# Attention and product-key experts on one core: candidate sums on GpSimd, weights matmuls by quarters, other operand forms

## What was changed

In attention the carry is saved with a `tensor_reduce` (maximum over one column) in place of a `tensor_copy`; the epsilon of both layernorms is added on GpSimd in place of VectorE; and the inverse root of the head norm is left in PSUM, so that the multiplication on VectorE reads one operand from PSUM and one from SBUF. In the experts the candidate sums go from VectorE to GpSimd. The weights matmuls are issued in four quarters of 16 token pairs, where each PSUM bank holds one row half of a quarter, and not in eight groups where each bank holds both halves of 8 pairs; the second halves came one group later before. The similarity load comes ahead of the other loads in its queue. The constant that folds tokens into pairs follows the new order of tokens.

```diff
...
@@ -339,6 +340,7 @@
         def _(pool):
             nc.gpsimd.memset(w_low[:], 0.0).then_inc(s_const, 1)
             nc.gpsimd.memset(mhalf[:], -0.5)
+            nc.gpsimd.memset(eps4[:], LN_EPS)
             nc.gpsimd.memset(eps[:], LN_EPS)
             nc.gpsimd.memset(zero[:], 0.0)
             nc.gpsimd.memset(ones4[:], 1.0)
@@ -351,6 +353,8 @@
             def head_rstd(n):

                 pool.wait_ge(s_var, n + 1)
+                nc.gpsimd.tensor_tensor(veps[:], mv[:, :, 1], eps4[:], ALU.add)
+                pool.drain()
                 nc.gpsimd.tensor_tensor(rstd[:], veps[:], mhalf[:], ALU.pow)
                 pool.drain()
                 nc.gpsimd.tensor_tensor(mr[:], mv[:, :, 0], rstd[:], ALU.mult)
@@ -359,6 +363,8 @@

             def tail_rstd(n):
                 pool.wait_ge(s_var2, n + 1)
+                nc.gpsimd.tensor_tensor(veps2[:], mv2[:, :, 1], eps4[:], ALU.add)
+                pool.drain()
                 nc.gpsimd.tensor_tensor(rstd2[:], veps2[:], mhalf[:], ALU.pow)
                 pool.drain()
                 nc.gpsimd.tensor_tensor(mr2[:], mv2[:, :, 0], rstd2[:], ALU.mult)
@@ -500,7 +506,7 @@
                 act.wait_ge(s_ms, n + 1)
                 nc.scalar.activation(sq[:], pm[:].rearrange("p c t -> p (c t)"), ACT.Ln, bias=eps[:, 0:1]).then_inc(s_lns, 1)
                 act.wait_ge(s_lns, n + 1)
-                nc.scalar.activation(sq[:], sq[:], ACT.Exp, scale=-0.5).then_inc(s_rms, 1)
+                nc.scalar.activation(pm[:].rearrange("p c t -> p (c t)"), sq[:], ACT.Exp, scale=-0.5).then_inc(s_rms, 1)

             def tail_x2t(n):
                 if not none_before(n):
@@ -617,9 +623,8 @@
             def head_var(n):
                 dve.drain()
                 for s in range(SUB):
-                    nc.vector.bn_aggr(mv[:, s, :], st[:, s, :])
-                dve.drain()
-                nc.vector.tensor_scalar(veps[:], mv[:, :, 1], LN_EPS, None, ALU.add).then_inc(s_var, 1)
+                    i = nc.vector.bn_aggr(mv[:, s, :], st[:, s, :])
+                i.then_inc(s_var, 1)

             def head_low(n, b, c):

@@ -637,7 +642,7 @@
                 if g == 0:
                     dve.wait_ge(s_rms, n + 1)
                 ts = slice(g * TILE, (g + 1) * TILE)
-                nc.vector.tensor_tensor(og[:, ts], og[:, ts], sq[:, ts], ALU.mult).then_inc(s_ogn, 1)
+                nc.vector.tensor_tensor(og[:, ts], pm[:, g, :], og[:, ts], ALU.mult).then_inc(s_ogn, 1)

             def tail_x1(n, half):
                 if half == 0:
...
@@ -707,7 +711,8 @@
             def save_carry(n, b, j):
                 dve.wait_ge(s_scan, n * UNITS + 4 * j + 4)
                 u = 4 * j
-                nc.vector.tensor_copy(carry[b][:, u:u + 4], state[:, u % NS:u % NS + 4, TILE - 1]).then_inc(s_carry, 1)
+                nc.vector.tensor_reduce(carry[b][:, u:u + 4], state[:, u % NS:u % NS + 4, TILE - 1:TILE], AX.X,
+                                        ALU.max).then_inc(s_carry, 1)

             def heavy(n, b, tail, head, cov, stats):

@@ -1339,7 +1344,7 @@

         ps_s = ps("ps_s", [P, 512])
         ps_h = [ps(f"ps_h{i}", [P, 4, P]) for i in range(2)]
-        ps_a = [ps(f"ps_a{i}", [P, 2, 8, ELO]) for i in range(4)]
+        ps_a = [ps(f"ps_a{i}", [P, CP, ELO]) for i in range(4)]
         ps_o = ps("ps_o", [P, 512])

         s_xs = [sem(f"e_xs{i}") for i in range(2)]
...
@@ -1364,7 +1370,7 @@
         s_rtt = sem("e_rtt")
         s_uh = sem("e_uh")
         s_oc = sem("e_oc")
-        s_a = sem("e_a")
+        s_a = [sem(f"e_a{i}") for i in range(2)]
         s_g = sem("e_g")
         s_h = sem("e_h")
         s_gh = sem("e_gh")
@@ -1429,10 +1435,10 @@
             load_xs(3, 1)

             def period(m, it, i, first, left):
+                if left > 4:
+                    load_xs(m + 4, i)
                 if left > 2:
                     load_xt(m + 2, i)
-                if left > 4:
-                    load_xs(m + 4, i)
                 load_x1(m, i)
                 if not early(m):
                     store(m - 2, i)
@@ -1454,6 +1460,11 @@
                 pool.drain()
                 pairs(nc.gpsimd, code, ix[:], iy[:])
                 pool.drain().then_inc(s_dec, 1)
+
+            def sums(m):
+                pool.wait_ge(s_big, m + 1)
+                pairs(nc.gpsimd, cand, s8[:, 0:FH, :], s8[:, FH:QG, :])
+                pool.drain().then_inc(s_sum, 1)

             def lookup(m, half):
                 if half == 0:
...
@@ -1508,6 +1521,8 @@
                 if left > 2:
                     lookup(m + 2, 1)
                 low(m, i, 1, left)
+                if left > 3:
+                    sums(m + 3)
                 if left > 2:
                     routed(m + 2)
                 low(m, i, 2, left)
@@ -1649,35 +1664,18 @@
                                                 stop=c == EG - 1)
                 last.then_inc(s_h, 1)

-            def gate_row(j, n, b, part):
-
-                c, p = j // 2, j % 2 * 8 + n
-                rows = slice(b * FH * TOPK, (b + 1) * FH * TOPK)
-                return nc.tensor.matmul(ps_a[j % 4][:, b, n, :], uh[c][rows, p, :], vl[c][rows, part, p, :], start=part == 0,
-                                        stop=part == 1)
-
-            def weights(m, j):
-
-                if j % 2 == 0:
-                    pe.wait_ge(s_oc, NQ * m + j // 2 + 1)
-                reach(pe, s_g, m * AG + j - 3)
-                before = j > 0 or not (isinstance(m, int) and m == 0)
-                reach(pe, s_half, m * AG + j)
-                for n in range(8):
+            def weights(m, c):
+
+                pe.wait_ge(s_oc, NQ * m + c + 1)
+                reach(pe, s_g, m * AG + 2 * c - 2)
+                for p in range(CP):
                     for part in range(2):
-                        first_half = gate_row(j, n, 0, part)
-                        if before:
-                            last = gate_row((j - 1) % AG, n, 1, part)
-                first_half.then_inc(s_half, 1)
-                if before:
-                    last.then_inc(s_a, 1)
-
-            def weights_end():
-                pe.wait_ge(s_half, SUBTILES * AG)
-                for n in range(8):
-                    for part in range(2):
-                        last = gate_row(AG - 1, n, 1, part)
-                last.then_inc(s_a, 1)
+                        for b in range(2):
+                            rows = slice(b * FH * TOPK, (b + 1) * FH * TOPK)
+                            last = nc.tensor.matmul(ps_a[c % 2 * 2 + b][:, p, :], uh[c][rows, p, :], vl[c][rows, part, p, :],
+                                                    start=part == 0, stop=part == 1)
+                            if p == CP - 1 and part == 1:
+                                last.then_inc(s_a[b], 1)

             def combine(m, i, j):

@@ -1704,7 +1702,8 @@
                 if not early(m):
                     combine(m - 2, i, AG - 1)
                 for j in range(AG):
-                    weights(m, j)
+                    if j % 2 == 0:
+                        weights(m, j // 2)
                     if left > 1 and j == 3:
                         turn(m + 1, 2 * m + 9 if left > 4 else 2 * SUBTILES)
                     if left > 4:
@@ -1715,7 +1714,6 @@
                         combine(m - 1, 1 - i, j - 1)

             passes(pe, period)
-            weights_end()
             combine(SUBTILES - 2, 0, AG - 1)
             for j in range(AG):
                 combine(SUBTILES - 1, 1, j)
@@ -1727,14 +1725,12 @@
                 dve.wait_ge(s_ss, 2 * m + 2)
                 nc.vector.memset(held[:], 0.0)
                 for g in range(QG):
-                    nc.vector.max(s8[:, g, :], ss[i][:, g * KEYS:(g + 1) * KEYS])
-
-            def sums(m):
-                dve.drain()
-                pairs(nc.vector, cand, s8[:, 0:FH, :], s8[:, FH:QG, :])
+                    last = nc.vector.max(s8[:, g, :], ss[i][:, g * KEYS:(g + 1) * KEYS])
+                last.then_inc(s_big, 1)

             def indices(m, i, lo, hi):
                 if lo == 0:
+                    dve.drain()
                     reach(dve, s_dec, m)
                     nc.vector.memset(held_i[:], 0.0)
                 for g in range(lo, hi):
@@ -1743,6 +1739,8 @@
                     last.then_inc(s_simu, 1)

             def best(m):
+                dve.wait_ge(s_sum, m + 1)
+                nc.vector.memset(held[:], 0.0)
                 for h in range(FH):
                     nc.vector.max(top[:, h, :], cand[:, h, :])
                 dve.drain()
@@ -1792,7 +1790,8 @@

             def high_hot(m, c):
                 dve.wait_ge(s_rtt, NQ * m + c + 1)
-                reach(dve, s_a, (m - 1) * AG + 2 * c + 2)
+                for b in range(2):
+                    reach(dve, s_a[b], NQ * (m - 1) + c + 1)
                 nc.vector.tensor_tensor(split(uh[c][:]), whole(iota), along(c, 0, EHI), ALU.is_equal).then_inc(s_uh, 1)

             def low_hot(m, c):
```

(25 more changed lines are left out.)

## The program it belongs to

```python
def attn(x):                       # x: (2, 4096, 256), 16 heads of 16
    q, k, v = silu(x @ Wq), silu(x @ Wk), x @ Wv
    f, g = sigmoid(x @ Wf1 @ Wf2), sigmoid(x @ Wg1 @ Wg2)
    S = f[..., :, None] * S + k[..., :, None] * v[..., None, :]   # scan over 4096 tokens
    og = einsum('bhk,bhkv->bhv', q * D ** -0.5, S) * g
    og = og * rsqrt(mean(og * og, -1) + EPS)
    return (og * norm_weight) @ Wo
def ffn(x):
    q = batch_norm(x @ w_q)                                       # over all tokens
    sim = einsum('pbnhd,hkpd->pbnhk', q, keys)                    # 8 heads, 2 sides, 64 keys
    sx, ix = top_k(sim[0], 8); sy, iy = top_k(sim[1], 8)
    scores, pk = top_k(all sums sx + sy, 8)                       # 8 of 64 pairs
    h = softmax(scores) * gelu(x . down_embed[indices])           # 4096 experts
    return sum over experts of h * up_embed[indices]
x = x + attn(layernorm(x)); out = x + ffn(layernorm(x))
```

## The kernel as it stood

| | before |
|---|---|
| median of 3 runs | 3399.54 us (3397.66 to 3414.37) |
| profiled execution | 3400.24 us, span 3398.4 us |
| PE busy | 2977.8 us (88%) |
| DVE busy | 3066.4 us (90%) |
| ACT busy | 1615.6 us (48%) |
| POOL busy | 2208.6 us (65%) |

### Its profile

One profiled execution on the slowest core, in us unless ns is written; L12 is line 12 of the kernel. 1 busy time (PEld: TensorE's weight loads), 2 busy tenths in 40 slices (PEclk: granted clock), 3 DMA queues, 4 the chain that ended last, 5 costly groups with the idle time before them and its releaser, 6 DMA issues.

```text
span 3398.4 us, 105635 instructions
## 1 busy us (share of the span) xinstructions
PE 2977.8 (88%) x39299; PEld 2114.1 (62%) x39299; DVE 3066.4 (90%) x8653; ACT 1615.6 (48%) x2421; POOL 2208.6 (65%) x2608
## 2 busy tenths in 40 slices
PE   5888887888888756599999999999999999999999
PEld 2333343333433345378778777877878787787777
DVE  5999999999999845799999999999999999999995
ACT  3233433334333122355565556566556655655654
POOL 4888888888888800456566556656655665665664
PEclk8899999999999866699999999999999999999999
DMA  4332223232223120000000000000000000000000
GB/s 150 87 99 90 87 86 96 90 99 89 83 90 93 65 95 12 9 18 18 21 19 20 18 21 18 18 21 21 16 20 21 18 18 21 21 17 19 21 15 15
DMA packets 118571, 157.77 MB, mean 46 GB/s; under 512 B 15168, under 2 KB 82656, under 8 KB 117568
## 3 DMA queue, kind: packets, MB, share of 16 engines
q1 hardware_dynamic: 118208, 152.10, 14.6%
HBM read 105.92 MB, written 33.55 MB: 41 GB/s over the span
## 4 chain that ended last, share of the span: by engine, by line
PE 26%; DVE 20%; issue 6%; DVEq 4%; DMA 4%; SPq 0%; POOL 0%; POOLq 0%; ACT 0%
PE ps_a L1656 4%; PE ps_h L1646 4%; DMA exs<-x2t_dram 4%; PE ps_h L1648 3%; PE ps_h L1647 3%; DVE s L1730 3%; PE ps_s L1625 3%; DVE i L1741 3%; PE ps_o L1688 3%; PE ps_o L1690 3%; PE ps_o L1689 3%; DVE stage L1809 2%; DVE uh L1796 2%; DVE cand L66 2%; DVEq L1800 2%
## 5 line engine op out<-in xcount | busy, mean ns | idle before, releaser
L1493 POOL TENSOR_TENSOR gp<-stage,gp 128x512 f16<-128x512 f32 x512 | 596.4, 1170 | 695.5 <-DVE vl L1802 337.3
L398 POOL TENSOR_TENSOR prod<-state,q_s 128x512 f32<-128x512 f32 x512 | 657.5, 1290 | 128.1 <-DVE state L704 121.1
L1646 PE MATMUL ps_h<-ext,down_t 128*128 128x128 f16 x4096 | 726.6, 222 | 0.4 <-ACT stage L1555 0.4
L1648 PE MATMUL ps_h<-ext,down_t 128*128 128x128 f16 x4096 | 724.9, 221 | 0.0
L1647 PE MATMUL ps_h<-ext,down_t 128*128 128x128 f16 x4096 | 724.7, 221 | 0.0
L868 PE MATMUL o_ps<-prod,red 128*128 128x512 f32 x1024 | 571.2, 643 | 118.4 <-DVE og L633 115.3
L1564 ACT ACTIVATE gp<-stage 128x512 f16<-128x512 f32 x512 | 322.2, 629 | 662.8 <-DVE stage L1809 662.5
L1688 PE MATMUL ps_o<-up_s,gp 128*128 128x256 f16 x2048 | 559.0, 273 | 19.1 <-POOL gp L1493 19.0
L1690 PE MATMUL ps_o<-up_s,gp 128*128 128x256 f16 x2048 | 558.9, 273 | 0.0
L1689 PE MATMUL ps_o<-up_s,gp 128*128 128x256 f16 x2048 | 558.9, 273 | 0.0
L704 DVE TENSOR_TENSOR_SCAN state<-fb,carry,kv 128x512 f32<-128x512 f32 x320 | 402.8, 1269 | 44.7 <-ACT fb L491 36.9
(11 more groups left out here) (226 smaller groups left out, 5805.7 us busy)
## 6 DMA issues: line engine op xcount, KB each, us to landing
v_d<-v_dram SPq DMA_DIRECT2D x192, 256.0 KB
v_s<-v_p SPq DMA_DIRECT2D x192, 64.0 KB, 2.0
x_in<-in_L_attn_x SPq DMA_DIRECT2D x16, 512.0 KB, 3.9
v_dram<-v_f SPq DMA_DIRECT2D x16, 512.0 KB, 3.1
x_res<-in_L_attn_x SPq DMA_DIRECT2D x16, 512.0 KB, 5.8
x2t_dram<-x2t SPq DMA_DIRECT2D x16, 512.0 KB, 3.0
x_dram<-x SPq DMA_DIRECT2D x16, 512.0 KB, 4.3
exs<-x2t_dram SPq DMA_DIRECT2D x64, 128.0 KB, 3.3
```

Of the source, the lines that this page charges most:

```text
L398: nc.gpsimd.tensor_tensor(prod[:, u % NPROD, :], state[:, u % NS, :], q_s[b][:, u // D, :], ALU.mult).then_inc(s_prod, 1)
L1493: nc.gpsimd.tensor_tensor(gp[i][:, 1, :, ts], gh[i][:, j], gp[i][:, 0, :, ts], ALU.subtract).then_inc(s_gl, 1)
L1646: nc.tensor.matmul(out_k, down_t[:, 0, c, l, :], xt[i][:, 0, c, :], start=c == 0, stop=False)
L1648: last = nc.tensor.matmul(out_k, down_t[:, 1, c, l, :], xt[i][:, 0, c, :], start=False, stop=c == EG - 1)
```

## Forecast, written ahead of the run

VectorE, with GpSimd close behind, was taken to bound attention, and TensorE's work and waits the experts. The sum 3399.5 - 72 (attention) - 74 (experts) = 3253 us gave a forecast of 3255 us, between 3200 and 3320.

## On the chip

Change in run time: -5.3%.

| | before | after |
|---|---|---|
| median | 3405.01 us (4 runs, 3397.66 to 3414.37) | 3224.18 us (4 runs, 3223.46 to 3224.59) |
| ratio | | 0.9467, 95% interval 0.9439 to 0.9495 |
| attention stage (first to last spread matmul) | 46.6 to 1173.9: 1127.3 us | 48.2 to 1129.0: 1080.8 us |
| experts stage (first to last up-table matmul) | 1439.1 to 3395.1: 1956.0 us | 1390.4 to 3219.5: 1829.1 us |
| profiled span | 3398.4 us | 3222.8 us |

A forecast was written before the change was run, and what follows sets the result against it.

The forecast's parts named there:

- both of its terms: Attention: 72 us saved over 16 passes; experts: 74 us saved over 62 periods.
- the load (1.07 us a period): Experts: loading the similarity input first in its queue ends TensorE's 13.9 us wait, saving 1.07 us a period.
- out of the way: Experts: moving candidate sums and small calls off VectorE frees 2.0 us a period or more, so VectorE no longer limits.
- that term: Experts: 1.2 us saved in each of 62 periods, 74 us in all.
- the wait for VectorE's one-hot tiles: Experts: TensorE stands 3.8 us for the one-hot tile; relieving VectorE gives perhaps 0.2 us more a period.
- its floor of 29.3 us: Experts: TensorE's own busy time, 29.3 us, is the least a period can take, against about 31 us before.
- the way to no gain at all: Both stages: VectorE's waits only move on, GpSimd limits attention, gates come in bursts; about 3425 us; chance of slower 0.03.
- their order I count as nothing: Experts: the weights matmuls stay as many and row halves still alternate, so reordering them was given no gain.
- the short operations: Attention: VectorE's carry copies (694 ns) and epsilon adds (about 1.0 us) were read as waits for something GpSimd holds.
- 4.5 us a pass: Attention: of some 6 us VectorE loses in each pass, 4.5 us counted as gain, 72 us over 16 passes.
- the next limit: Attention: GpSimd, busy 62.5 us of a pass and given two small adds, limits the gain to 4.5 us.

## Afterwards

### Why the prediction was right in the total and wrong in both of its terms

**The total.** 3255 us were forecast, in a range of 3200 to 3320, and 3224.18 us measured: right in direction, 146 us of gain forecast and 181 measured. The forecast put half of it into attention (72 us) and half into the experts (74 us). Measured were 46.5 and 126.9 us, by the stages of the two traces. Attention was put too high and the experts too low, and that the sum came within 31 us is in part luck.

**The main cause** is in the experts: two limits close together were taken away at once. Before, VectorE was busy 385.4 of 400 us and TensorE 380.5, with 13.9 us of waiting for the similarity load. With the load in front of its queue alone the kernel became 25 us faster, since VectorE then set the period; with the candidate sums on GpSimd alone 23 us, since TensorE still waited 15.8 us in 400 for the load and VectorE 18.2 us for TensorE; with both 105 us, with TensorE busy 400.0 of 400 us. The whole experts stage, in us, with the busy time of the two engines in it:

| kernel | experts stage | TensorE busy | VectorE busy |
|---|---|---|---|
| before | 1956.0 | 1859.2 | 1851.2 |
| load in front alone | 1931.4 | 1852.2 | 1847.1 |
| candidate sums on GpSimd alone | 1928.7 | 1846.9 | 1754.0 |
| both | 1844.6 | 1835.7 | 1755.2 |
| weights matmuls by quarters alone | 1925.1 | 1809.5 | 1851.0 |
| changed (all of these and the attention edits) | 1829.1 | 1801.2 | 1755.6 |

Each single edit stops some 25 to 31 us on, at a limit that it leaves in place; the load and the sums together leave TensorE 8.9 us of idle time. The forecast named both edits, but gave the gain to the load (1.07 us a period) and called the sums a way of getting VectorE "out of the way". That part of the mechanism was right.

**The size of that term was not.** The forecast took off 1.2 us a period, for the wait for the load and a part of the wait for VectorE's one-hot tiles (its own 1.07 and 0.2 make 1.27, or 79 us and not 74), though its floor of 29.3 us for TensorE's work, 1.8 us below the period, was the better figure: with the load in front and the sums on GpSimd the stage is 111.4 us shorter, 1.74 us a period. TensorE's idle time fell by 88 us, from 96.8 to 8.9 us, also what was waited for VectorE and GpSimd. The other 23.5 us, a fifth, are TensorE's busy time for the same work; the granted clock of 400 us went from 0.99 to 1.00, and a similarity matmul from 388 to 383 ns. The forecast took at least 2.0 us a period off VectorE for the sums; its busy time fell by 1.5 us (97 us in 64 periods). Other VectorE instructions became longer in that kernel (a subtraction of 64 columns went from 304 to 495 ns). That fits the mechanism which the forecast had named as the way to no gain at all, a wait for GpSimd that only moves to the next instruction; it can have taken back about a quarter.

**The step that failed outright in the experts** is "their order I count as nothing", said of the weights matmuls. Issued in four quarters and not in eight groups, with nothing else changed, they made the kernel 35 us faster; on top of the load and the sums they shortened the experts stage by 15.5 us more (1844.6 to 1829.1). TensorE's weight loads pause 0.21 us each time it goes over to matmuls of 64 rows, and it goes over four times a period and not eight. Counting equal numbers of matmuls hid the stops between the kinds. On top of the others it gave less: in the changed kernel VectorE is busy 388.8 of 400 us and waits for no other engine, so it is the limit again.

**Attention: why the short operations were long** was read rightly. The copy of four columns took 694 ns since it waited for the GpSimd multiplication that was running, and 131 ns as a reduction; the epsilon adds (about 1.0 us on VectorE) took 0.2 us on GpSimd. VectorE's busy time in the stage fell from 1047.3 to 951.6 us, 6.0 us for each of 16 passes, as forecast.

**What that is worth** was wrong, 4.5 us a pass forecast and 2.9 measured (46.5 us in 16 passes; with the attention edits alone the kernel was 45 us faster). So was the reason given for holding it back, that GpSimd becomes the next limit. GpSimd's own busy time fell, from 983.7 to 973.1 us, in spite of the two adds, since its multiplications of the states went from 1291 to 1270 ns. And with another 3.5 us a pass taken off it, by leaving out most of the splitting of the values, the stage shortened by only 3.8 us of 1080.8 and a pass in mid-stage not at all. What VectorE no longer works it waits: 4.3 us a pass for other engines before, 7.0 us after. What grew most is the wait for TensorE's spread values, 3.2 us a pass where 1.05 to 1.5 us stood in the same place.

**What stays open** is what holds attention's pass at 68.2 us. TensorE stands 6.3 us for VectorE's output gate just before that wait, and works at half clock behind it. But the kernel before had a stop of 7.2 us in the same place, also with a lower clock behind it. Making the gate two units earlier brought TensorE's wait there down to 1.6 us, but it then stood 6.1 us at its next fixed stop, and the kernel became 23 us slower. And with less work on GpSimd VectorE's wait for the spread values was 2.0 us and not 3.2, and the pass took 68.3 us all the same. So that wait is a sign of the limit and not shown to be the limit itself. Removing both stops wasn't tried, nor were the three attention edits taken apart.

### What to carry to other kernels

Where two engines are both above 95% busy, look for what each waits for that the other doesn't cause, and expect little of one edit alone: here 25 and 23 us singly made 105 us together. A new wait that stands where a gain was lost isn't thereby its cause: look for a run or a pass in which it is shorter, and see whether the time is. A short operation with a duration hundreds of nanoseconds above its size is a wait in disguise; lay the other engine's instructions beside it in time. Count the changes between kinds of matmul as well as the matmuls.

### What the runs showed of the hardware

A VectorE addition of 32 columns took 1414 ns for the length of a GpSimd operation of 1413 ns, and 184 ns at its shortest; on the instruction it is all busy time, so the 385 us busy of 400 were partly waiting. The same addition took 251 ns on GpSimd. TensorE's weight loads paused 0.21 us on going over to 64-row matmuls, with 32 matmuls in the block behind and with 64. Where TensorE had stood 6.3 us, the granted clock was 0.52 over the next 6.4 us, and four blocks ran at about half speed before it was back at 1.00; where it had stood 7.2 us, in the kernel before, the clock was 0.66 over the next 6 us, and it was the third block that ran faster again. The same attention code took 1127.3 us in one trace and 1141.8 us in another, at a mean granted clock of 0.92 and 0.89.
